# A relational graph layer: gathered source rows of 32 floats instead of 128, and where they are spread over the partitions

**Trace summary.** How to read it: one execution, slowest core, us unless ns; L and a number is a source line. 1 busy time by engine, 2 the same in 40 slices (tenths; PEclk the granted TensorE clock), 3 DMA queues, 4 the chain that set the end, 5 groups by cost and what they waited for, 6 DMA issues and landing times.

```text
span 5885.3 us, 65460 instructions
## 1 busy us (share of the span) xinstructions
PE 4306.7 (73%) x23924; PEld 1895.9 (32%) x24179; DVE 2985.8 (51%) x5125; ACT 906.6 (15%) x1615; POOL 3196.6 (54%) x3330
## 2 busy tenths in 40 slices
PE   5868888888887777417677777777777777777751
PEld 2434444444443333203233322322232233222321
DVE  5733444444443333335556555655665555556654
ACT  3311111111110101100111111111111111111111
POOL 6556666666665545364444555555555544555535
PEclk8989899999998888758888888888888888888885
DMA  6123233333332222321233343334334333344321
GB/s 251 22 72 72 71 71 73 76 74 72 72 73 66 64 60 61 76 50 34 75 93 94 94 101 93 95 93 97 99 95 99 96 93 94 93 96 101 96 61 30
DMA packets 491374, 485.18 MB, mean 82 GB/s; under 512 B 258547, under 2 KB 395216, under 8 KB 488880
## 3 DMA queue, kind: packets, MB, share of 16 engines
q1 hardware_dynamic: 354672, 267.20, 18.8%
q0 software_dynamic: 106432, 131.97, 10.4%
q10 hardware_dynamic: 29952, 81.80, 3.8%
HBM read 333.95 MB, written 146.69 MB: 82 GB/s over the span
## 4 chain that ended last, share of the span: by engine, by line
another core or an unknown queue 36%; PE 34%; issue 12%; DVE 7%; ACT 4%; ACTq 1%; DMA 0%; DVEq 0%; POOL 0%; POOLq 0%
PE psum L1426 8%; PE psum L1511 5%; PE psum L1576 4%; PE psum L1462 3%; PE psum L1520 2%; PE psum L1549 2%; DVE late L1257 2%; PE psum L1402 2%; PE psum L1537 2%; PE psum L1587 1%; PE psum L1472 1%; PE psum L1682 1%; PE psum L1573 1%; PE psum L1412 1%
## 5 line engine op out<-in xcount | busy, mean ns | idle before, releaser
L700 POOL DMA_INDIRECT xg<-h_dram,src_idx x1540 | 1477.4, 959 | 1416.2 <-ACT early L896 716.5
L700 POOL DMA_INDIRECT xg<-in_x_dram,src_idx x1392 | 1334.6, 959 | 872.2 <-issue 315.2
L1257 DVE TENSOR_TENSOR late<-late,psum 128x512 f32<-128x512 f32 x1664 | 1094.1, 683 | 1015.0 <-remote 619.3
L1426 PE MATMUL psum<-early,late 128*128 128x448 bf16 x5712 | 1221.4, 366 | 140.8 <-issue 127.9
L1511 PE MATMUL psum<-comp,sel 128*128 128x512 bf16 x1426 | 597.9, 443 | 577.6 <-DVE late L1257 443.7
L1426 PEld LDWEIGHTS psum<-early,late 128*128 128x128 bf16 x5712 | 555.4, 100 | 851.5 <-issue 410.2
L1055 DVE TENSOR_TENSOR late<-psum,lane_hot 128x448 f32<-128x448 f32 x272 | 169.2, 622 | 713.9 <-issue 343.7
L1511 PEld LDWEIGHTS psum<-comp,sel 128*128 128x128 bf16 x1664 | 164.6, 104 | 1106.6 <-DVE late L1257 713.3
L1520 PE MATMUL psum<-late,basis 128*32 128x512 f32 x3328 | 460.9, 627 | 15.1 <-issue 11.0
L1587 PE MATMUL psum<-x,late 128*128 128x448 bf16 x1344 | 380.6, 353 | 5.1 <-issue 5.1
L1164 DVE TENSOR_TENSOR_SCAN scan<-fresh,scan,psum 128x512 f32<-128x512 bf16 x103 | 131.8, 1280 | 433.9 <-remote 226.7
(11 more groups left out here) (159 smaller groups left out, 4714.2 us busy)
## 6 DMA issues: line engine op xcount, KB each, us to landing
sp_in<-spread SPq DMA_DIRECT2D x208, 256.0 KB
late<-type_dram SPq DMA_DIRECT2D x104, 512.0 KB
sum_rows<-early ACTq DMA_DIRECT2D x104, 512.0 KB
spread<-late SPq DMA_DIRECT2D x16, 1664.0 KB
ea<-in_edge_t SPq DMA_DIRECT2D x104, 256.0 KB
keep<-keep_dram SPq DMA_DIRECT2D x832, 32.0 KB, 1.9
max_rows<-out ACTq DMA_DIRECT2D x104, 256.0 KB
xg<-h_dram,src_idx POOLq DMA_INDIRECT x1540
```

The costliest lines, as they stand in the source:

```text
L700: pool.indirect_dma_start(out=out, out_offset=None, in_=table, in_offset=bass.IndirectOffsetOnAxis(ap=index, axis=0), engine_sem=pool_issu ...
L1257: dve.tensor_tensor(prod[:, n % G_BUFS, :], x4[:, s.slot(2), g, :], bank[C_BANK[n]][:, :], ALU.mult).then_inc(prod_ready, 1)
L1426: last_ = pe.matmul(hot_bank[tile_slot(s, t)], class_hot[s.slot(2)][:, c, HOT - hot_tiles(s) + t, :], x_parts[:, c, q, :], start=c == 0 an ...
```

**Old kernel.**

| | us |
|---|---|
| time, median of 3 runs | 5902.64 (5887.42 to 5904.62) |
| the profiled execution's own time | 5887.09 |
| its span | 5885.3 |
| PE busy | 4306.7 (73%) |
| VectorE (DVE) busy | 2985.8 (51%) |
| ScalarE (ACT) busy | 906.6 (15%) |
| GpSimd (POOL) busy | 3196.6 (54%) |
| from 2700 to 5500 us, inside layer 1: PE, DVE, ACT busy | 2087.5, 1651.4, 486.0 |

**Reference program.**

```python
x = h[src]                                     # gathered rows of 32 floats
y = h[dst]
c = w_comp[etype]                              # 16 coefficients of an edge
xb = jnp.einsum('ei,bio->ebo', x, weight)
msg = jnp.einsum('eb,ebo->eo', c, xb)
x_hat = x @ A1_w.T + A1_b                      # the key
y_hat = y @ A2_w.T + A2_b + rel_emb[etype]     # the query
a = jnp.tanh(jax.nn.relu(jnp.sum(x_hat * y_hat, axis=-1) / scale))
...
nei = jax.ops.segment_sum(a[:, None] * msg, dst, num_segments=N)
last_e = jax.ops.segment_max(jnp.arange(E, dtype=jnp.int32), dst, num_segments=N)
curr = h[src[last_e]] @ self_loop_weight
```

**Modification.** h is stored once, and a gathered row is 32 floats. Four transposes a step turn the 16 tiles, so that 32 partitions hold each stream; ScalarE copies the result to `xs`, and from there makes `x4` with sixteen copies of 32 partitions each, which a new semaphore `x4_ready` reports to VectorE. Eight of them stand behind the copy of the gathered rows into the result tile, eight behind the copy and store of the step before (`finish`). The key is one product of `xs` with a block-diagonal weight of 128 x 128, in place of eight small ones that read `x4`. The picked rows (built by a one-hot product rather than gathered) need no products of their own in the transposing. Some semaphores of the first stages are merged.

```diff
-        h_dram = dram("h_dram", [NODES, 4 * F])
+        h_dram = dram("h_dram", [NODES, F])
...
-        key = psum[:, 0:2, 0:LEN // 2]
+        key = bank[0]
...
-                for k in range(4):
-                    sp.dma_start(h_nodes[:, cols, k, :], h[:, cols, :]).then_inc(h_out, 16)
+                sp.dma_start(h_nodes[:, cols, :], h[:, cols, :]).then_inc(h_out, 16)
...
-            def x4_copy(s, g):
-
-                wait_step(act, s, x_turned[1], each=STREAMS, more=g - 3)
-                act.copy(x4[:, s.slot(2), g, :], bank[g % 2][:, :]).then_inc(x_ready[1], 1)
+            def x_copy(s):
+
+                u = s.slot(2)
+                wait_step(act, s, x_turned[1])
+                wait_step(act, s, key_done, lag=2)
+                wait_step(act, s, x4_ready, each=STREAMS, lag=2)
+                act.copy(xs[:, u, :], bank[0][:, :]).then_inc(x_ready[1], 1)
+
+            def x4_copies(s, a, b):
+
+                u = s.slot(2)
+                wait_step(act, s, x_ready[1])
+                wait_step(act, s, prod_ready, each=SLOTS, lag=2)
+                for g in range(a, b):
+                    for k in range(4):
+                        last_ = act.copy(x4[F * k:F * k + F, u, g, :], xs[F * g:F * g + F, u, :])
+                    last_.then_inc(x4_ready, 1)
...
                 if ahead.exists() and not picked_early(ahead):
-                    for g in range(STREAMS):
-                        x4_copy(ahead, g)
+                    x_copy(ahead)
                     src_copy(ahead)
+                    x4_copies(ahead, 0, 2)
                 if behind.exists():
                     finish(behind)
+                if ahead.exists() and not picked_early(ahead):
+                    x4_copies(ahead, 2, STREAMS)
...
-                for j in range(TILES):
-                    row = j * STREAMS + g
-                    if row < early_tiles(s) if picked_early(s) else picked_row and row == SLOTS - 1:
-
-                        for b in range(4):
-                            last_ = pe.matmul(out[F * b:F * b + F, j, :], xg[:, s.slot(2), row, 0:F],
-                                              ident[:, :], start=True, stop=True, tile_position=(0, F * b))
-                    else:
-                        last_ = pe.transpose(out[:, j, :], xg[:, s.slot(2), row, :], ident[:, :])
+                for j in range(TILES):
+                    last_ = pe.transpose(out[:, j, :], xg1[:, s.slot(2), j * STREAMS:(j + 1) * STREAMS, :],
+                                         ident[:, :])
                 last_.then_inc(x_turned[1], 1)
...
-                for g in range(STREAMS):
-                    for c in range(2):
-                        last_ = pe.matmul(bank[c][F * g:F * g + F, 0:half], a1w[rows * c:rows * c + rows, :],
-                                          x4[rows * c:rows * c + rows, s.slot(2), g, half * c:half * c + half],
-                                          start=True, stop=True, tile_position=(rows * c, F * g))
-                last_.then_inc(key_done, 1)
+                pe.matmul(key, a1w[:, :], xs[:, s.slot(2), :], start=True, stop=True).then_inc(key_done, 1)
```

More of the change, by code:

```diff
@@ L193, in build @@
         b2 = sb("b2", [P, F])
-        a1w = sb("a1w", [P, F])
+        a1w = sb("a1w", [P, P])
         a1b = sb("a1b", [P, 1])
@@ L259, in build @@
         lane_hot = sb("lane_hot", [P, HOT, PICK])
-        xg = sb("xg", [P, 2, SLOTS, 4 * F])
-        xg0 = xg[:, :, :, :].rearrange("p a k (b f) -> p (a k b f)", f=F).rearrange(
-            "p (u k f) -> p u k f", u=PRE, f=F)
+        rows_in = sb("rows_in", [P, PRE * SLOTS * F])
+        xg0 = rows_in[:, :].rearrange("p (u k f) -> p u k f", u=PRE, f=F)
+        xg1 = rows_in[:, 0:2 * SLOTS * F].rearrange("p (u k f) -> p u k f", u=2, f=F)
+        xs = rows_in[:, 2 * SLOTS * F:2 * SLOTS * F + 2 * LEN].rearrange("p (u n) -> p u n", u=2)
         ea = sb("ea", [P, 2, LEN])
@@ L409, in build @@
         src_copied = sem("src_copied")
+        x4_ready = sem("x4_ready")
         hot_in = sem("hot_in")
@@ L427, in build @@
         lane1_ready = sem("lane1_ready")
-        early_out = sem("early_out")
         early_loaded = [sem(f"early_loaded{u}") for u in range(2)]
         early_built = sem("early_built")
-        early_lanes = sem("early_lanes")
         early_done = sem("early_done")
@@ L436, in build @@
         pool_issued = sem("pool_issued")
-        waits_passed = {nc.sync: sem("sp_passed"), nc.gpsimd: sem("pool_passed")}
         N_CONST = 16
@@ L445, in wait_count @@
             eng.wait_ge(semaphore, count)
-            if not s.known and eng in waits_passed:
-                eng.sem_inc(waits_passed[eng], 1)
         def wait_in(eng, s, semaphores, each=16):
@@ L511, in build @@
         hot_v = hot_dram.rearrange("(s p) n -> s p n", p=P)
-        h_nodes = h_dram.rearrange("(p t) (c f) -> p t c f", p=P, f=F)
+        h_nodes = h_dram.rearrange("(p t) f -> p t f", p=P)
         y_nodes = y_dram.rearrange("(p t) f -> p t f", p=P)
@@ L594, in _ @@
             sp.dma_start(early_dram.rearrange("(p n) -> p n", p=P), class_no[:, HOT_COLS:CLASS_COLS]
-                         ).then_inc(early_out, 16)
-            sp.wait_ge(class_out, 16)
-            sp.wait_ge(early_out, 16)
+                         ).then_inc(class_out, 16)
+            sp.wait_ge(class_out, 32)
             class_load(Step(PRE, 0, 0))
@@ L782, in _ @@
             gather(rows4[:, :], y_dram, heads4[:, :], ends_in)
-            pool.wait_ge(h_out, 4 * 16 * CHUNKS)
+            pool.wait_ge(h_out, 16 * CHUNKS)
             def gathers1(s):
                 wait_count(pool, s, idx_in[1][s.slot(2)], (s.earlier(2) + s.slot(2)) * 16)
-                wait_step(pool, s, x_turned[1], each=STREAMS, lag=2)
+                wait_step(pool, s, x_turned[1], lag=2)
                 wait_step(pool, s, src_copied, lag=2)
@@ L791, in gathers1 @@
                         pool.wait_ge(coef_done, SLOTS * (s.at - 3) + 10 + k - SLACK1)
-                    gather(xg[:, s.slot(2), k, :], h_dram, src_idx[:, s.slot(2), k:k + 1],
+                    gather(xg1[:, s.slot(2), k, :], h_dram, src_idx[:, s.slot(2), k:k + 1],
                            gathered[1][s.slot(2)])
@@ L796, in _ @@
             for k in range(EARLY_TILES - SLOTS, SLOTS):
-                gather(xg[:, 1, k, :], h_dram, src_idx[:, 1, k:k + 1], gathered[1][1])
+                gather(xg1[:, 1, k, :], h_dram, src_idx[:, 1, k:k + 1], gathered[1][1])
             for n in range(EARLY1, STEPS):
@@ L895, in src_copy @@
                 wait_out(act, s, stored[1])
-                act.copy(out1[s.slot(4)][:, :, F:2 * F], xg[:, s.slot(2), :, 0:F]).then_inc(src_copied, 1)
+                act.copy(out1[s.slot(4)][:, :, F:2 * F], xg1[:, s.slot(2), :, :]).then_inc(src_copied, 1)
             def finish(s):
@@ L910, in step1 @@
                 if ahead.exists() and not picked_early(ahead):
-                    for g in range(STREAMS):
-                        x4_copy(ahead, g)
+                    x_copy(ahead)
                     src_copy(ahead)
+                    x4_copies(ahead, 0, 2)
                 if behind.exists():
                     finish(behind)
+                if ahead.exists() and not picked_early(ahead):
+                    x4_copies(ahead, 2, STREAMS)
             for n in range(EARLY1):
-                for g in range(STREAMS):
-                    x4_copy(Step(4, 0, n), g)
+                x_copy(Step(4, 0, n))
                 src_copy(Step(4, 0, n))
+                x4_copies(Step(4, 0, n), 0, STREAMS)
             comp_copies(Step(4, 0, 0))
@@ L1246, in find_score @@
                 wait_step(dve, s, key_done)
-                score2, query2 = (tile.rearrange("p (c n) -> p c n", c=2) for tile in (score, query))
-                dve.scalar_tensor_tensor(score2, key, a1b[:, 0:1], query2, ALU.add, ALU.mult
+                dve.scalar_tensor_tensor(score, key, a1b[:, 0:1], query, ALU.add, ALU.mult
                                          ).then_inc(score_ready, 1)
@@ L1256, in product @@
                     wait_step(dve, s, msg_done, each=KCH, more=k - 3 - G_BUFS // STREAMS)
+                if k == 0:
+                    wait_step(dve, s, x4_ready, each=STREAMS, more=g - STREAMS + 1)
                 dve.tensor_tensor(prod[:, n % G_BUFS, :], x4[:, s.slot(2), g, :],
@@ L1290, in add_hot @@
                 wait_step(dve, s, hot1_read, more=-FIRST_HOT1)
-                dve.tensor_reduce(xg[:, s.slot(2), SLOTS - 1, 0:F], picks1.rearrange("p h f -> p f h"), AX.X,
+                dve.tensor_reduce(xg1[:, s.slot(2), SLOTS - 1, :], picks1.rearrange("p h f -> p f h"), AX.X,
                                   ALU.add).then_inc(hot1_ready, 1)
@@ L1328, in pick_early @@
                 u, size = n % 2, [P, PICK, F]
[L1329 to L1332, removed]
+                link(dve.tensor_tensor(lane_hot[:, u:u + 1, :], bc(lane_id[:, :], [P, 1, PICK], 1),
```

(59 more changed lines are left out.)

**After the run.** Change in run time: +3.8%.

The changed kernel took 6120.78 us (median of 10 runs, 6060.3 to 6146.15), the kernel before 5886.32 us on the same chip (10 runs): a ratio of 1.0383, with a 95% interval of 1.035 to 1.0417. It is slower by 3.8%; the medians differ by 234 us. The ratios in this document are those on record with their intervals, and the quotient of two medians can differ from them by up to 0.2%. The profiled execution of the changed kernel has a span of 6120.2 us.

What follows compares the result with a forecast made beforehand. Pace set by 104 layer 1 steps, about 28 us each: PE nearly gapless, engines waiting at the start. +3.0 - 1.3 = +1.7 us, about a third absorbed, +1.2 us over about 100 steps: +120 us, 6020 us, range 5780 to 6180.

Steps and rivals of the forecast that it cites:

- That the eight early copies are free: ScalarE, layer 1 step: half of the sixteen copies (about 9 us) run in idle time after the source copy, costing nothing.
- That the late copies delay the tanh and with it the composition: Eight copies (4.3 to 4.7 us) between result copy and tanh; composition up to 3.9 us later, 3 us in the mean.
- That the stall at the step's start absorbs about a third of the net loss: Engines' wait at a layer 1 step's start: takes up about a third of +1.7 us, leaving +1.2 us.
- That PE saves 1.3 us a step: PE, layer 1 step: fewer transposes save 1.8 us, a dearer key takes some back; 1.1 to 1.5 us net.
- The other side: Step's start: PE's lighter load shrinks the wait and hides eight copies, gaining 1.3 plus 0.7 us, 5700 us; faster 0.33.

**Why the prediction was right, and where its sizes were off.**

The prediction said 6020 us, within 5780 to 6180, and slower; measured were 6120.78 us against 5886.32.

The main cause, outright: eight ScalarE copies of 615 ns stand between the copy of the last step's result and the tanh, at a point of a step where PE and VectorE both wait for ScalarE. The tanh came 6.08 us after the result copy's start instead of 1.76. With those eight copies moved ahead of the result copy, and nothing else changed, the kernel took 5579.53 us beside 5831.25 us for the kernel before on the same chip (ratio 0.9583), in place of a ratio of 1.0383. Eight idle copies put at the same place of the kernel before cost it 236 us (6067.75 us, one run).

Per step the prediction added up +3.0 us for the later tanh, -1.3 us for PE and -0.5 us taken up by the stall at the step's start, +1.2 us in all. Measured were +4.32, -1.83 and -0.41 us, +2.05 us in all. The stall is the wait from the end of the transposes that the result copy reads to that copy; PE's dense part, in which the saving shows, runs from the composition to the end of the next such transposes. The direction was right, the total was short by 0.85 us a step, and the misses of the first two terms partly cancelled.

- **That the eight early copies are free.** Right. Eight idle copies put at that place of the kernel before left its time as it was (ratio 1.0002), and in the changed kernel even all sixteen, 10.06 us, fitted there.
- **That the late copies delay the tanh and with it the composition.** Right in mechanism, and the term with the largest miss: 3 us of delay in the mean were forecast and 4.32 us measured. The prediction took the tanh to begin 4.9 us after the result copy's start, from 0.6 us for that copy and 4.3 us for the eight. The eight took 5.01 us, and ScalarE stood another 0.45 us between them and the result copy in one step, which makes about the 6.08 us. The 0.9 us taken off because the tanh sometimes waited for other things already were about right: it had come 1.76 us after the result copy in the mean, 0.8 us later than in the step that the prediction read. From 3500 to 5000 us of the changed kernel the composition waited for the tanh 49 times, in every step.
- **What the prediction left out.** The products of the third and fourth stream wait for the late copies too: 97.5 us of VectorE's idle time in 50 steps. What this adds to the time is not separated. With the tanh ahead of the copies and this wait left in, the kernel took 5830.39 us (ratio 1.0015), about halfway between the two; but there two copies of the composition's result also came later, and PE was busy for 20.9 us a step at a granted clock of 0.82, against 19.0 us at 0.87 with all copies early.
- **That the stall at the step's start absorbs about a third of the net loss.** Near in size: 0.5 us were forecast, and the wait before the result copy went from 7.21 to 6.80 us, 0.41 us. As a share it is a sixth of the net +2.47 us. The prediction gave no reason for a third.
- **That PE saves 1.3 us a step.** Right in mechanism, too small. The dense part of a step became 1.83 us shorter. By busy time, from 3500 to 5000 us: transposes and picked rows went from (131.7 + 23.3) / 53.5 = 2.9 to 0.62 us, the key from 0.66 to 1.02 us, together 1.9 us. The 23.3 us were the products of the picked rows in the kernel before. The key had been taken at 1.4 us, the mean of the sum of the scores, which has the same shape. That mean holds matmuls at the lower clock: in the kernel before, one pair took 2.08 us where the granted clock was 0.50, and the next 1.12 us where it was 1.00.
- **The other side.** The prediction's strongest way to a faster kernel was that the stall at the start shrinks once PE has fewer instructions and DMA less to move, and that the copies hide; it gave 5700 us. As the kernel stands this did not happen, for the copies did not hide. With all sixteen copies moved ahead of the result copy a step took 25.12 us instead of 28.09, and the stall was 5.39 us instead of 7.21. That PE's or DMA's smaller load shortened the stall is not shown, for in the kernel before with eight idle copies ahead of the result copy, on the same chip and with neither load changed, it was 5.46 us. Against that kernel the gain of 2.59 us a step lies in the dense part (1.67 us) and between result copy and tanh (0.98 us).

What holds PE's signals back at a step's start stays open in all kernels. In one step of the changed kernel, PE's transposes end at 4003.44 us by the records, but ScalarE's copy of their result and VectorE's first product, which wait for different PE instructions, begin within 0.04 us of each other at 4011.11 and 4011.15. Those PE times are modelled. The Trainium skill, Perfetto Trace Analysis, section "Tensor Engine Instruction (MATMUL, LD_WEIGHTS)", says the same of the end time, that the profiler estimates it and doesn't observe it; the gap of 7.7 us here shows how far the end of a PE row can be from what its reader sees.

**What to carry to other kernels.**

An engine that is busy for a quarter of the span can set the pace (ScalarE had 23% in the kernel before with eight idle copies, and 29% in the changed one), and what a piece of its work costs depends on where in its program it stands: 5 us a step of copies were free behind the source copy, and cost 236 us of 5831 between the result copy and the tanh. Before putting work on such an engine, look for the instruction that others wait for in each step, and put the new work into the idle time ahead of it, not between it and what releases it. A copy over 32 partitions cost as much here as one over 128 (615 and 619 ns for 512 floats each), so spreading a tile by partition blocks costs four times the copies.

**What the runs showed of the hardware that wasn't expected.**

- ScalarE's copy of 32 x 512 fp32 from SBUF took 615 ns, one of 128 x 512 from SBUF 619 ns and one of 128 x 512 from PSUM 585 ns. Sixteen in a row took 10.06 us, 629 ns each with the gap between two.
- One fp32 product of 128 x 128 by 512 columns took PE 1.02 us a step, where eight products of 64 x 32 weights by 256 columns had taken 0.66 us for the same result.
- PE's granted clock from 2700 to 5400 us was 0.87 before, 0.82 in the changed kernel, 0.83 with the tanh ahead of the late copies and 0.87 with all copies early. In the changed kernel the lower level lay in a wait: in one step PE had nothing from 4007 to 4010 us at a granted clock of 1.00, and from 4013 to 4019 us it was busy for 1.06 us at 0.50. With the tanh ahead it lay in PE's dense work, where eight matmuls took 1.94 us at 0.50 and 1.07 us at 1.00.
